# Moving the output projection one round later in an attention kernel, with its banks and the normalizations reordered

**Profiler page.** One profiled execution on the slowest core, in us unless ns is written; L12 is line 12 of the kernel. 1 busy time (PEld: TensorE's weight loads), 2 busy tenths in 40 slices (PEclk: granted clock), 3 DMA queues, 4 the chain that ended last, 5 costly groups with the idle time before them and its releaser, 6 DMA issues.

```text
span 480.2 us, 21978 instructions
## 1 busy us (share of the span) xinstructions
PE 438.4 (91%) x8571; PEld 401.9 (84%) x8571; DVE 400.7 (83%) x1039; ACT 324.7 (68%) x742; POOL 287.2 (60%) x335
## 2 busy tenths in 40 slices
PE   3886999999999999999999999999999999899745
PEld 1786889898989998989989998999999899798634
DVE  5786898988888888999888888889988888777751
ACT  3340577777777777777777777778777777666653
POOL 3132576666666666766666766677666666655641
PEclk9997999999999999999999999999999999979995
DMA  7634331222222111122222221112222111101101
GB/s 227 248 70 134 73 113 45 68 68 67 67 68 67 45 56 55 44 67 67 67 67 67 67 57 49 55 43 63 67 67 67 46 45 45 45 4 49 46 23 44
DMA packets 38455, 32.77 MB, mean 68 GB/s; under 512 B 3279, under 2 KB 37278, under 8 KB 38046
## 3 DMA queue, kind: packets, MB, share of 16 engines
q1 hardware_dynamic: 38422, 32.43, 23.9%
q10 hardware_dynamic: 8, 0.00, 0.0%
HBM read 15.12 MB, written 8.39 MB: 49 GB/s over the span
## 4 chain that ended last, share of the span: by engine, by line
PE 38%; DVE 22%; issue 14%; POOL 11%; DVEq 2%; ACT 1%; POOLq 1%; ACTq 0%
DVE scores L799 10%; PE proj L1057 8%; PE s_all L1007 8%; PE proj L967 7%; PE s_all L1016 6%; POOL scores L401 6%; PE proj L990 5%; DVE zT_lo L682 3%; POOL h_lo L409 3%; DVE score_max L809 3%; PE av_ps L1030 2%; POOL x_all L415 2%; DVE h_silu L855 1%; DVE q_blocks L786 1%; DVEq L799 1%
## 5 line engine op out<-in xcount | busy, mean ns | idle before, releaser
L401 POOL TENSOR_TENSOR scores<-scores,score_max 128x512 f32<-128x512 f32 x128 | 145.8, 1150 | 143.8 <-DVE score_max L809 143.8
L799 DVE TENSOR_TENSOR scores<-s_all,mask_bias 128x512 f32<-128x512 f32 x128 | 84.8, 683 | 28.3 <-PE s_all L1007 26.5
L541 ACT ACTIVATE h_half<-proj,shift,gain 128x64 f32<-128x64 f32 x256 | 79.3, 414 | 40.6 <-PE proj L1042 40.6
L809 DVE TENSOR_REDUCE score_max<-scores 128x8 f32<-128x512 f32 x128 | 84.5, 681 | 2.2
L1016 PE MATMUL s_all<-ident,scores 128*128 128x128 f32 x512 | 69.3, 278 | 10.5 <-DVE scores L799 6.8
L530 ACT ACTIVATE probs_T<-s_all 128x512 f32<-128x512 f32 x128 | 69.2, 594 | 13.7 <-PE s_all L1016 13.6
L1030 PEld LDWEIGHTS av_ps<-v_blocks,probs_T 128*64 128x64 f32 x2048 | 64.6, 141 | 10.4 <-issue 10.2
L1030 PE MATMUL av_ps<-v_blocks,probs_T 128*64 128x34 f32 x2048 | 68.5, 227 | 4.7 <-issue 4.7
L1016 PEld LDWEIGHTS s_all<-ident,scores 128*128 128x128 f32 x512 | 57.1, 142 | 17.1 <-DVE scores L799 10.2
L967 PE MATMUL proj<-zT_hi,w_hi 128*128 128x256 f32 x252 | 57.6, 311 | 1.6 <-ACT h_half L541 0.8
L1007 PE MATMUL s_all<-k_rows,q_blocks 32*64 32x64 f32 x4096 | 51.3, 231 | 3.3 <-DVE bias_row L721 1.2
(11 more groups left out here) (102 smaller groups left out, 871.9 us busy)
## 6 DMA issues: line engine op xcount, KB each, us to landing
v_blocks<-v_stage SPq DMA_DIRECT2D x128, 68.0 KB, 2.1
x_all<-in_x SPq DMA_DIRECT2D x32, 256.0 KB, 2.9
out_dram<-x_all SPq DMA_DIRECT2D x32, 256.0 KB, 2.2
mask_bias<-in_mask_BxS_ff SPq DMA_DIRECT2D x3, 1280.0 KB, 8.3
w_emb<-in_L_cond_emb_w SPq DMA_DIRECT2D x1, 1024.0 KB, 8.4
probs_T<-in_L_cond_q_w SPq DMA_DIRECT2D x1, 256.0 KB, 3.0
probs_T<-in_L_cond_k_w SPq DMA_DIRECT2D x1, 256.0 KB, 3.3
probs_T<-in_L_cond_v_w SPq DMA_DIRECT2D x1, 256.0 KB, 3.8
```

Of the source, the lines that this page charges most:

```text
L401: pool.tensor_tensor(scores[:, b, :, :], scores[:, b, :, :], score_max[:, b, :].rearrange("p (j o) -> p j o", o=1).broadcast_to((P, J, N)) ...
L541: last = nc.scalar.activation(h_half[:, c, b, :], y_ps[:, c * UT + b * N:c * UT + (b + 1) * N], ACT.Identity, scale=gain[:, c, bass.ds(u * ...
L799: nc.vector.tensor_tensor(scores[:, b, :, :].rearrange("p (x g) m -> p x g m", g=C), s_all[:, :].rearrange("p (x b g m) -> p b x g m", x=H ...
L809: nc.vector.tensor_reduce(score_max[:, b, :], scores[:, b, :, :], AX.X, ALU.max)\
```

**Timings so far.**

| what | value |
|---|---|
| median of 3 runs | 480.38 us (480.04 to 485.03) |
| profiled execution: its own time | 482.01 us |
| profiled execution: span of the trace | 480.2 us |
| TensorE matmul busy | 438.4 us (91%) |
| VectorE busy | 400.7 us (83%) |
| ScalarE busy | 324.7 us (68%) |
| GpSimd busy | 287.2 us (60%) |
| mean granted TensorE clock | 0.971 of full speed |

**Task.**

```python
def _L0_cond_ref(x, emb, src_mask, norm_w, norm_b, q_w, q_b, k_w, k_b, v_w, v_b, emb_w, emb_b, sb_norm_w, sb_norm_b, out_w, out_b):
    ...
    xn = layer_norm(x, norm_w, norm_b)
    q = (xn @ q_w + q_b).reshape(Bx, Tx, H, -1)
    k = (xn @ k_w + k_b).reshape(Bx, Tx, H, -1)
    att = jnp.einsum('bnhl,bmhl->bnmh', q, k)
    mask = src_mask.reshape(Bx, 1, Tx, 1)
    att = att + (1.0 - mask) * -1000000.0
    att = jax.nn.softmax(att, axis=2)
    v = ((xn @ v_w + v_b) * src_mask[:, :, None]).reshape(Bx, Tx, H, -1)
    y = jnp.einsum('bnmh,bmhl->bnhl', att, v).reshape(Bx, Tx, Dx)
    e = jax.nn.silu(emb) @ emb_w + emb_b
    scale, shift = jnp.split(e[:, None, :], 2, axis=2)
    h = layer_norm(y, sb_norm_w, sb_norm_b) * (1.0 + scale) + shift
    h = jax.nn.silu(h) @ out_w + out_b
    return x + h
```

**Modification.** The output projection of unit u-2 moves from round u to round u+1 (it is called with u-3), and so do the residual addition and the store. The second normalization of a unit (`norm_y`) moves from the start of ScalarE's round to the end of the round before. The rounding of h moves to the end of ScalarE's round and `silu_h` to near the end of VectorE's. TensorE transposes yn ahead of attend, and projects k directly behind q, ahead of the first two score transposes. z, q and v now use bank 0; yn, k and the output use bank 1. The statistics of x and its reciprocal root are formed three units ahead instead of two, and ScalarE normalizes x in the middle of its round. VectorE finds the third maximum ahead of placing q and does the statistics of y earlier. Five rounds instead of three are written out ahead of the loop.

```diff
@@ -275,7 +275,7 @@
...
 
-        LOOPED = 3
+        LOOPED = 5
         TURNS = (NU - 2 - LOOPED) // 2
@@ -354,12 +354,13 @@
...
                     load(u + 6, (u + 6) // 2, u % 2)
-                if is_unit(u - 2):
-                    store(u - 2)
+                if is_unit(u - 3):
+                    store(u - 3)
                 if is_unit(u + 1):
...
                     load_mask_bias(u + 2, MASK_CUTS[u + 2], MASK_CUTS[u + 3])
+            store(LAST - 2)
             store(LAST - 1)
@@ -431,18 +432,21 @@
...
                     subtract_max(u, 0)
+                if is_iteration(u, 0):
+                    rstd_x(2)
+                if is_unit(u):
                     subtract_max(u, 1)
...
                     subtract_max(u, 3)
+                if is_unit(u - 1):
+                    rstd_y(u - 1)
+                if is_unit(u + 3):
+                    rstd_x(u + 3)
                 if is_unit(u - 2):
                     h_low(u - 2)
-                if is_unit(u + 2):
-                    rstd_x(u + 2)
-                if is_unit(u - 1):
-                    rstd_y(u - 1)
 
@@ -500,7 +504,7 @@
...
 
-            def evacuate_k(u, k_ps=proj[0]):
+            def evacuate_k(u, k_ps=proj[1]):
 
@@ -510,7 +514,7 @@
...
 
-            def stage_v(u, p, v_ps=proj[1]):
+            def stage_v(u, p, v_ps=proj[0]):
 
@@ -531,7 +535,7 @@
...
 
-            def modulate_h(u, y_ps=proj[0]):
+            def modulate_h(u, y_ps=proj[1]):
 
@@ -546,6 +550,8 @@
...
                 act.wait_ge(silu_ready, u + 1)
+                if since(u, 1):
+                    act.wait_ge(out_done, u)
                 nc.scalar.activation(h_hi[:, :, :], h_silu[:, :, :], ACT.Copy).then_inc(h_hi_ready, 1)
@@ -581,17 +587,15 @@
...
                 if is_unit(u - 2):
-                    norm_y(u - 2)
                     modulate_h(u - 2)
-                if is_unit(u - 2):
                     tanh_h(u - 2)
+                if is_unit(u + 2):
+                    norm_x(u + 2)
+                if is_unit(u + 1):
+                    evacuate_k(u + 1)
                 if is_unit(u):
...
                     exp_scores(u, 1)
-                if is_unit(u + 1):
-                    evacuate_k(u + 1)
-                if is_unit(u - 2):
-                    round_h(u - 2)
                 if is_unit(u + 1):
@@ -599,22 +603,24 @@
...
                     exp_scores(u, 3)
-                if is_unit(u + 2):
-                    norm_x(u + 2)
+                if is_unit(u - 1):
+                    norm_y(u - 1)
+                if is_unit(u - 2):
+                    round_h(u - 2)
 
...
             act.wait_ge(mod_ready, 1)
-            iteration(2, 0)
+            for u in range(2, LOOPED):
+                iteration(u, u % 2)
             loop(act, iteration)
...
                 iteration(u, u % 2)
-            norm_y(LAST - 1)
             modulate_h(LAST - 1)
             tanh_h(LAST - 1)
+            norm_y(LAST)
             round_h(LAST - 1)
-            norm_y(LAST)
-            modulate_h(LAST, proj[1])
+            modulate_h(LAST, proj[0])
             tanh_h(LAST)
@@ -777,14 +783,14 @@
...
 
-            def place_q(u):
+            def place_q(u, q_ps=proj[0]):
 
...
                     last = nc.vector.scalar_tensor_tensor(
-                        out=q_blocks[:, :, h2, :], in0=proj[1][:, :].rearrange("p (x n) -> p x n", n=N),
+                        out=q_blocks[:, :, h2, :], in0=q_ps[:, :].rearrange("p (x n) -> p x n", n=N),
                         scalar=head_rows[:, h2:h2 + 1],
@@ -851,14 +857,14 @@
...
                 if since(u, 1):
-                    dve.wait_ge(out_done, u)
+                    dve.wait_ge(h_lo_ready, u)
                 nc.vector.scalar_tensor_tensor(
...
 
-            def add_residual(u, out_ps=proj[0]):
+            def add_residual(u, out_ps=proj[1]):
                 dve.wait_ge(out_done, u + 1)
@@ -866,7 +872,7 @@
...
             norm_x_stats(1, 1)
-            place_q(0)
+            place_q(0, first_proj[Q])
             norm_x_mean(1)
@@ -882,6 +888,10 @@
...
                     find_max(u, 0)
+                if is_iteration(u, 0):
+                    norm_x_stats(2, 0)
+                    norm_x_mean(2)
+                    norm_x_variance(2)
                 if is_unit(u + 1):
@@ -889,47 +899,42 @@
...
                     mask_scores(u, 3)
+                    find_max(u, 2)
                 if is_unit(u + 1):
...
                 if is_unit(u):
-                    find_max(u, 2)
                     find_max(u, 3)
-                if is_unit(u - 2):
-                    silu_h(u - 2)
-                if is_unit(u + 2):
-                    norm_x_stats(u + 2, p)
+                if is_unit(u - 1):
+                    invert_sums(u - 1, 0)
+                    invert_sums(u - 1, 1)
+                    form_y(u - 1, 0)
+                    form_y(u - 1, 1)
+                    norm_y_stats(u - 1)
+                if is_unit(u + 3):
+                    norm_x_stats(u + 3, 1 - p)
+                if is_unit(u - 1):
+                    norm_y_mean(u - 1)
+                    norm_y_variance(u - 1)
                 if is_iteration(u, 0):
...
                     form_mask_bias(1)
-                if is_unit(u + 2):
-                    norm_x_mean(u + 2)
-                if is_unit(u - 1):
-                    invert_sums(u - 1, 0)
-                if is_unit(u + 2):
-                    norm_x_variance(u + 2)
-                if is_unit(u - 1):
-                    invert_sums(u - 1, 1)
-                    form_y(u - 1, 0)
-                    form_y(u - 1, 1)
-                if is_unit(u - 1):
-                    norm_y_stats(u - 1)
-                    norm_y_mean(u - 1)
-                if is_iteration(u, 0):
                     gain_and_shift()
-                if is_unit(u - 1):
-                    norm_y_variance(u - 1)
+                if is_unit(u + 3):
+                    norm_x_mean(u + 3)
+                    norm_x_variance(u + 3)
                 if is_iteration(u, 1):
...
                 if is_unit(u - 2):
-                    add_residual(u - 2)
-
-            iteration(0, 0)
-            iteration(1, 1)
-            iteration(2, 0)
+                    silu_h(u - 2)
+                if is_unit(u - 3):
+                    add_residual(u - 3)
+
+            for u in range(LOOPED):
+                iteration(u, u % 2)
             loop(dve, iteration)
@@ -939,10 +944,11 @@
...
             norm_y_variance(LAST)
+            add_residual(LAST - 2, proj[0])
             silu_h(LAST - 1)
...
             silu_h(LAST)
-            add_residual(LAST, proj[1])
+            add_residual(LAST, proj[0])
 
@@ -950,8 +956,8 @@
...
                 pe.wait_ge(z_ready, u + 1)
-                if since(u, 4):
-                    pe.wait_ge(result_ready, u - 3)
+                if since(u, 2):
+                    pe.wait_ge(v_staged, u)
                 for c in range(C):
@@ -962,24 +968,23 @@
...
                     for i, (w, zT, c) in enumerate(parts):
-                        if n == Q and g == 0 and i == 2 * C:
-                            pe.wait_ge(zT_lo_ready, u + 1)
                         last = nc.tensor.matmul(bank[:, g * UT:(g + 1) * UT], w[:, n, c, g * P:(g + 1) * P],
...
 
-            def project_q(u):
+            def project_q(u, bank=proj[0]):
                 pe.wait_ge(zT_hi_ready, u + 1)
-                if since(u, 1):
-                    pe.wait_ge(v_staged, u)
-                project(Q, u, proj[1]).then_inc(q_done, 1)
-
-            def project_k(u, bank=proj[0]):
+                pe.wait_ge(zT_lo_ready, u + 1)
+                project(Q, u, bank).then_inc(q_done, 1)
+
+            def project_k(u, bank=proj[1]):
                 if since(u, 3):
                     pe.wait_ge(h_ready, u - 2)
+                elif u == 1:
+                    pe.wait_ge(v_staged, 1)
                 project(K, u, bank).then_inc(k_done, 1)
 
-            def project_v(u, bank=proj[1]):
+            def project_v(u, bank=proj[0]):
                 pe.wait_ge(q_ready, u + 1)
@@ -1032,20 +1037,21 @@
...
 
-            def transpose_y(u, bank=proj[0]):
-                pe.wait_ge(zT_lo_ready, min(u + 4, NU) if isinstance(u, int) else u + 4)
-                if bank is proj[0] and isinstance(u, int) and u >= LAST - 2:
-                    pe.wait_ge(result_ready, u)
+            def transpose_y(u, bank=proj[1]):
                 pe.wait_ge(yn_ready, u + 1)
+                if since(u, 2):
+                    pe.wait_ge(result_ready, u - 1)
                 for c in range(C):
...
 
-            def project_out(u, bank=proj[0]):
-                if bank is proj[0]:
-                    pe.wait_ge(k_ready, min(u + 4, NU) if isinstance(u, int) else u + 4)
+            def project_out(u, bank=proj[1]):
+                if bank is proj[1]:
+                    pe.wait_ge(k_ready, min(u + 5, NU) if isinstance(u, int) else u + 5)
```

(23 more changed lines are left out.)

**Effect.** The edit saved 5.8% of the run time.

| | before | after |
|---|---|---|
| median | 480.21 us (478.79 to 485.03, 4 runs) | 452.87 us (452.22 to 454.1, 4 runs) |
| ratio | | 0.9417 (95%: 0.9348 to 0.9486) |
| span of the trace | 480.2 us | 452.3 us |
| mean granted TensorE clock in it | 0.971 | 0.968 |

The account below looks back on a forecast made before the run. TensorE was taken to set the steady round; 480.4 us less 22 for its removed waits and 1 net for epilogue and first rounds gave 457, stated as 458 us, 450 to 472 in 8 of 10 cases.

Parts of the forecast that it names:

- All three waits should go: Steady round: TensorE's waits for low part of h (0.24 us), masked scores (0.35) and modulation (0.27) vanish, 0.86 us together.
- A round of 12.5 us, 0.75 less, over about 29 rounds is 22 us: Steady rounds: each shortens by 0.75 us to 12.5 us, saving 22 us over about 29 rounds.
- 0.1 us was given back for v's projection: Steady round: v's projection comes soon after placing q (1.41 us), behind another maximum, costing about 0.1 us per round.
- VectorE becomes the next limit, with about 0.4 us of slack: Steady round: once TensorE's waits go, VectorE's 11.92 us of work is the next limit, leaving about 0.4 us.
- The rival drawn from it: Steady round, posed for the follow-ups: VectorE sets it, its work falling from 11.92 to about 11.4 us; no chance given.
- The earlier statistics in the first rounds may cost 1 us: First rounds: forming the statistics earlier may add 1 us to the kernel's time.
- In the epilogue 1 to 2 us: Epilogue: the last normalization of y no longer stands behind the rounding of h, saving some 1 to 2 us.
- The danger named: ScalarE's round end: late evacuation of z delays q 1.5 us; round 14.0 us, total 502; slower by over 1%: 0.06.

**Why the prediction was right, and which of its terms were off.**

**What the run showed.** Predicted were 458 us (450 to 472) from 480.4; measured 452.87, ratio 0.9417 (0.9348 to 0.9486). The direction and the mechanism were right, and the gain, 27.3 us instead of 22, was a fifth larger.

**The main cause.** TensorE sets the round, and before the change it stood still three times in each: for the masked scores, for the modulation that had to leave the shared PSUM bank before k, and for the low part of h. The change takes all three stalls off: in 23 steady rounds of the trace after no wait of TensorE for another engine of 0.15 us or more is left, the chain of waits is 86% PE against 38%, and the round fell from 13.28 to 12.47 us, by 0.81 us. The idle time ahead of the three weight loads, its short stretches counted, was 0.42 + 0.20 + 0.19 = 0.81 us a round before. Rounds 2 to 30 hold 24.3 of the 27.9 us between the traces. Undoing moves in the changed kernel brought the waits back: with k projected behind the score transposes again the round grew by 0.31 us (460.0 us); with the output projection in its old round by 0.31 us (464.6 us); with k and the transpose of yn both in their old places by 0.58 us (470.6 us). The first and the third leave 0.27 us for the modulation's wait. The three parts sum to 0.89 us, a little over the 0.81 gained.

**"All three waits should go": right,** with 0.86 us a round read from three idle times in the timeline, and 0.81 measured. The reading mixed two rounds: the wait of 0.24 us for the low part of h, at 241.28, belongs to the round that ends at 242.42, the other two (0.35 and 0.27) to the next. In that next round the gap ahead of the same load is 254.52 - 254.37 = 0.15 us:

```profile
254.07 0.30 PEld L1057 LDWEIGHTS proj<-w_out_lo,h_hi 128*128 128x128 f32 x2
254.52 0.30 PEld L1057 LDWEIGHTS proj<-w_out_hi,h_lo 128*128 128x128 f32 x2
```

So the round of 13.24 us held 0.77 us of waits, and TensorE's own work was 12.47 us and not 12.38.

**"A round of 12.5 us, 0.75 less, over about 29 rounds is 22 us": the size was a little low.** The round read from the trace was one of 13.24 us, where the mean was 13.28. And 0.1 us was given back for v's projection waiting on the placing of q. That wait exists, but it is 0.08 us in every second round, 0.04 on average. That the forecast round of 12.5 us is so close to the measured one is in part luck: own work read 0.09 us too short and a wait put 0.06 us too long nearly cancel. Measured: 12.47 us, 0.81 less, or 23.5 us over 29 rounds.

**"VectorE becomes the next limit, with about 0.4 us of slack": wrong.** That took its 11.92 us of work as fixed. It fell to about 11.4 us, mostly because silu went from 1.16 to 0.68 us at its new place in the round, and VectorE still waits 20.1 / 23 = 0.9 us a round for scores, as it did before the change (20.7 / 23). The rival drawn from it, that VectorE's shorter round is the gain, fell with the two runs that put back k's place alone and the output projection alone: in both, VectorE kept its 0.9 us of idle time while the round grew.

**"The earlier statistics in the first rounds may cost 1 us": not seen.** Round 2 started at 52.93 us, 1.6 us earlier than in the trace before. But that is no gain that the runs show either: in the kernel before with five instead of three rounds written out, which has the old statistics, round 2 started at 53.30, and in the five kernels with parts of the change undone, which have the new ones, between 52.76 and 53.95. A cost or a gain here is below this scatter.

**"In the epilogue 1 to 2 us": the mechanism is seen, the size is not settled.** TensorE's wait for the last normalization of y fell from 6.11 to 2.80 us, and round 31 and the epilogue took 1.98 us less. But the kernel before with five rounds written out, its epilogue unchanged, took 1.9 us more there than the kernel before (34.69 us), so one pair of traces does not give the size.

**The long rounds, not in the prediction.** The trace before had two rounds of 17.86 and 14.5 us behind the loop, the trace after has one of 17.31 us early, round 6. Writing out five rounds instead of three in the kernel before, with nothing else changed, gave 0.9937 (0.9906 to 0.9968), some 3 us, though the median of all ten runs was 480.87 us. In the traces of before and after the long rounds nearly cancel (7.8 us above the steady round before, 6.9 after, summed over rounds 2 to 30), so how much of these 3 us is in the measured gain stays open.

**The danger named, ScalarE's chain at the end of the round, did not come.** After the change ScalarE ends the rounding of h at 248.80 and is then idle for 0.41 us until TensorE has transposed z, so the evacuation of z is not late. But the parts do hang together: with the transpose of yn alone put back, k waited 1.5 us a round for the modulation and the kernel took 494.7 us; with yn, k and the output projection all put back and the rest of the new order kept, it took 493.4 us, slower than before. By the timeline the normalization of x in the middle of ScalarE's round then delays the rounding of h, and the output projection waits 0.71 us for its low part, where it waited 0.19 us on average before. That this normalization is the cause was not tried alone. With the projection a round later, and yn and k back, the wait for the low part was gone and the round 13.05 us.

**What to carry to other kernels.**

When one engine's modelled busy time fills the round (13.06 of 13.24 us here), look for its stalls in the idle times of its weight loads and sum those, within one round and over several, as a view can leave out the short ones; here the mean of 0.81 us was the whole gain of a round. A stage whose input is ready just too late can be moved one round later, and a stage whose output is wanted just too early can be moved ahead; here k could go ahead only with the transpose of yn, and so the modulation that frees the bank, ahead of it. Undo the parts singly before calling them independent: here the transpose of yn put back alone took the kernel from 452.9 to 494.7 us, more than all the moves bring.

**What the runs showed of the hardware.**

**VectorE and GpSimd.** Before, silu (two tensors from SBUF) started at 251.15, within a GpSimd subtraction, and took 1.16 us. In the kernel with yn, k and the output projection all put back it started at 245.35, just ahead of the subtraction, took 0.68 us, and the subtraction 1.42 instead of 1.04 us. The two subtractions merged in the first row below took 1.05 us, the one within which silu started, and 1.50 us, the one that started within silu. The timeline of the kernel before, its second subtraction by itself, then the timeline of that kernel:

```profile
250.72 2.50 POOL L401 TENSOR_TENSOR scores<-scores,score_max 128x512 f32<-128x512 f32 x2 [0.87 <-DVE score_max L809]
...
251.15 1.16 DVE L855 SCALAR_TENSOR_TENSOR h_silu<-h_tanh,h_half 128x512 f32<-128x512 f32 x1
```

```profile
251.73 1.50 POOL L401 TENSOR_TENSOR scores<-scores,score_max 128x512 f32<-128x512 f32 x1
```

```profile
245.35 0.68 DVE L860 SCALAR_TENSOR_TENSOR h_silu<-h_tanh,h_half 128x512 f32<-128x512 f32 x1
...
245.51 1.42 POOL L401 TENSOR_TENSOR scores<-scores,score_max 128x512 f32<-128x512 f32 x1 [0.42 <-DVE score_max L814]
```

The one that starts second is the one that gets longer. The Trainium skill, page "SBUF — State Buffer", section "Who interferes with whom", says that the only contention among engines is for the port pair that these two share, and that it is an exclusive lock; these rows agree. In the kernel after, silu took 0.68 us although it began at 246.42 within a GpSimd power of 128x2 elements (246.16 to 246.86), so not every overlap costs.

**The clock.** The long round of the kernel after starts at 104.85. TensorE stands still for 1.69 us in it with no releaser shown, and then runs at the lower of its two levels:

```profile
108.50 0.38 PE L963 MATMUL proj<-ident,z 128*128 128x128 f32 x2 [1.69 <-issue]
...
109.25 3.24 PE L1035 MATMUL av_ps<-v_blocks,probs_T 128*64 128x34 f32 x64
```

```profile
113.00:116.00 3.00, 3.00 (x15) 3.00 (x15) 0.96 (x2) 0.61 (x2) 1.92 (x2) 0.50 0.00 0
```

Attend took 3.24 us instead of 2.06, and the granted clock of 113 to 116 us is 0.50, that is 1.2 GHz. The round cost 17.31 - 12.47 = 4.8 us more than a steady one, of which 1.7 are the stall. The Trainium skill, page "TensorE: Matmul & The Clock Gate", section "What's actually happening", says that a gate grants the clock by how busy the engine has been; the trace agrees in so far as the fall follows a stall. Not every such stall brings the fall. In the same round of the kernel with k alone put back TensorE stood still for 1.52 us, attend then took 2.06 us, and the granted clock of 109.5 to 116 us was 1.00:

```profile
109.14 0.38 PE L962 MATMUL proj<-ident,z 128*128 128x128 f32 x2 [1.52 <-issue]
...
109.89 2.06 PE L1034 MATMUL av_ps<-v_blocks,probs_T 128*64 128x34 f32 x64
```

That round took 14.18 us, 1.4 more than a steady one of that kernel. What the engine waited for in that stall the traces do not show, and it was not tried.
